# One-core cross-attention stack: a front packed in 112 rows, context parts stored by one stage and loaded by another, two rounded parts in the ternary stage, int8 scales sent early

**Profiler page.** The page is one execution under the profiler, slowest core; times in us unless marked ns, Lnnn a source line. Parts: engine busy times, 40 slices in busy tenths (PEclk is TensorE's granted clock), DMA queues, the critical chain, the costliest instruction groups (busy, mean ns, idle before and its releaser), DMA issues. The chain is left out here.

```text
span 4474.1 us, 80311 instructions
## 1 busy us (share of the span) xinstructions
PE 3898.4 (87%) x30658; PEld 3401.6 (76%) x30658; DVE 2552.3 (57%) x6020; ACT 2174.5 (49%) x3644; POOL 1490.5 (33%) x1049
## 2 busy tenths in 40 slices
PE   7999439997999899699999857599999999999977
PEld 5777328896777699578777734599999999999976
DVE  6878554444666444566666546355555555555545
ACT  6888313332444344477767623244444444444433
POOL 2333003331000033011111005466555655556532
PEclk9999759998999899799999988799999999999998
DMA  4333116550000132211111015210100110000002
GB/s 128 110 106 110 33 55 175 166 135 10 1 1 1 57 116 77 75 55 47 56 46 55 8 57 138 73 33 26 31 24 29 33 33 24 28 29 29 29 1 75
DMA packets 168197, 259.38 MB, mean 58 GB/s; under 512 B 75916, under 2 KB 141644, under 8 KB 159036
## 3 DMA queue, kind: packets, MB, share of 16 engines
q1 hardware_dynamic: 167820, 254.25, 19.1%
HBM read 236.25 MB, written 17.98 MB: 57 GB/s over the span
## 5 line engine op out<-in xcount | busy, mean ns | idle before, releaser
L695 DVE CUSTOM_DVE_ANT_0 xh_soft<-xh_s,xh_mask 128x500 f32<-128x500 f32 x768 | 486.9, 675 | 141.5 <-PE xh_s L607 136.1
L617 PE MATMUL xh_t<-tables,xh_soft 128*125 128x128 f32 x3072 | 408.4, 284 | 26.7 <-ACT xh_probsT L866 18.9
L617 PEld LDWEIGHTS xh_t<-tables,xh_soft 128*125 128x125 f32 x3072 | 367.2, 190 | 84.0 <-issue 40.1
L1360 DVE CUSTOM_DVE_ANT_0 xg_soft<-xg_s,xgw_mask 128x500 f32<-128x500 f32 x384 | 246.7, 677 | 283.0 <-PE xg_s L1270 281.7
L859 ACT ACTIVATE xh_soft<-xh_soft,xh_neg_max 128x1500 f32<-128x1500 f32 x256 | 393.6, 1541 | 21.7 <-DVE xh_neg_max L703 21.6
L866 ACT ACTIVATE xh_probsT<-xh_t 125x512 f32<-125x512 f32 x640 | 338.4, 598 | 94.1 <-PE xh_t L617 94.1
L893 POOL TENSOR_TENSOR xh_ctx_low<-xh_ctxT,xh_ctx_high 128x1000 fp32r<-128x1000 f32 x90 | 209.9, 2346 | 452.0 <-ACT xh_ctx_high L846 448.4
L1414 ACT ACTIVATE xg_soft<-xg_soft,xg_neg_max 128x1500 f32<-128x1500 f32 x128 | 198.1, 1548 | 331.5 <-DVE xg_neg_max L1364 331.5
L1459 POOL TENSOR_TENSOR xg_soft<-xg_soft,xg_recip 128x1500 f32<-128x1500 f32 x128 | 344.0, 2688 | 10.0
L1294 PE MATMUL xg_o<-xg_probsT,xg_values 125*128 125x224 f32 x1536 | 301.3, 352 | 6.3 <-ACT xg_probsT L1421 5.3
L1294 PEld LDWEIGHTS xg_o<-xg_probsT,xg_values 125*128 125x128 f32 x1536 | 285.8, 190 | 6.9 <-ACT xg_probsT L1421 5.6
(11 more groups left out here) (515 smaller groups left out, 10699.2 us busy)
## 6 DMA issues: line engine op xcount, KB each, us to landing
xh_ctxT<-ctxT SPq DMA_DIRECT2D x32, 1500.0 KB, 7.3
xh_values<-ctx SPq DMA_DIRECT2D x16, 1500.0 KB
x_ctxT<-ctxT SPq DMA_DIRECT2D x16, 1500.0 KB, 22.3
x_ctx_rows<-ctx SPq DMA_DIRECT2D x16, 1500.0 KB
xgw_raw<-ctxT SPq DMA_DIRECT2D x48, 500.0 KB, 4.0
f1b_weight<-f_weights SPq DMA_DIRECT2D x32, 448.0 KB, 4.6
xh_mask<-mask_BxSxS_ff SPq DMA_DIRECT2D x32, 328.1 KB
f1b_wgu<-f_wgu SPq DMA_DIRECT2D x33, 256.0 KB, 2.7
```

What stands on the lines that cost most here:

```text
L617: mm = pe.transpose(bank[0:KC, i * 128:(i + 1) * 128], soft[m % 8][:, n * KC:(n + 1) * KC], ident)
L695: v.tensor_tensor_reduce(soft[m % 8][:, j * THIRD:(j + 1) * THIRD], bank[:, 0:THIRD], add, 1.0, -3.0e38, ALU.add, ALU.max, tops[g % 2][:, ...
L1360: v.tensor_tensor_reduce(soft[m % 3][:, cols], bank[:, 0:THIRD], mask[:, cols], 1.0, -3.0e38, ALU.add, ALU.max, tops[m % 2][:, j:j + 1]).t ...
```

**Starting point.**

| what | before |
|---|---|
| time, median of 3 | 4493.96 us (4483.81 to 4494.68) |
| span of the profiled execution | 4474.1 us (its own time is not among the three) |
| TensorE matmul busy | 3898.4 us, 87% |
| TensorE weight load busy | 3401.6 us, 76% |
| VectorE / ScalarE / GpSimd busy | 57% / 49% / 33% |
| HBM read / written | 236.25 MB / 17.98 MB, 57 GB/s over the span |

**Computes.**

```python
# pair 0: 16-head attention on the raw context (no projections), int8 feed-forward (704 wide)
# pair 1: linear attention, then a transformer block (32 heads of 128, 4 key heads, rotary,
#         causal over the 56 rows) whose feed-forward has 32 experts, top 8, and a shared one
# pair 2: 16-head attention, int8 q and o weights, projected keys and values,
#         then the ternary feed-forward:
xn = layernorm(x)
h = relu(xn @ ternary(W_fc).T) ** 2              # 256 -> 1024
y = rms_norm(h) @ ternary(W_proj).T              # 1024 -> 256
# pair 3: grouped attention (16 query heads, 4 key heads of 128, normed queries and keys),
#         then 8 experts, top 2, and a shared one
```

**Patch.** Four parts. The front of the transformer block packs its rotary tables, keys, queries and probabilities as 2 x 56 = 112 rows instead of 2 x 64 = 128. The second 16-head stage stores the high and low parts of every sequence's context to DRAM, and the grouped stage loads those parts in place of the raw context and no longer splits it. The ternary stage keeps its weights, which the rounded format holds exactly, as fp32r, and splits its activations in two parts, so each float32 product becomes two fp32r ones. The int8 stage sends the scales of each weight as soon as they are known, and waits for them where they are first used.

```diff
@@ second 16-head stage (kind == 2): store the parts @@
                 for b in range(B):
+                    if b + 1 < B or kind == 2:
+                        sy.wait_ge(s["low_done"], 3 * b + 3)
                     if b + 1 < B:
-                        sy.wait_ge(s["low_done"], 3 * b + 3)
                         sy.dma_start(ctxT[:, :, :], w["ctxT"][b + 1]).then_inc(s["ctx_in"], 16)
+                    if kind == 2:
+                        for i, part in enumerate((ctx_high[0], ctx_low[0])):
+                            sy.dma_start(w["parts"][i, b], whole(part[:, :, :])).then_inc(s["parts_out"], 16)
                     context_here(b + 1)
...
+                                a.wait_ge(s["parts_out"], 32 * b)
                         a.activation(ctx_high[0][:, :, cols], ctxT[:, :, cols], ACT.Copy).then_inc(s["high_done"], 1)
@@ grouped stage: load them @@
-                def third(n):
-                    b, j = n // 3, n % 3
-                    sy.dma_start(raw[:, :, :], w["ctxT"][b][:, :, j * THIRD:(j + 1) * THIRD]).then_inc(s["ctx_in"], 16)
+                def third(b, j):
+                    cols = slice(j * THIRD, (j + 1) * THIRD)
+                    sb.filled(sy, ("k", b - 1, 1, j, 1))
+                    sb.filled(sy, ("v", b - 1, 1, j, 1))
+                    for i, part in enumerate((ctx_high, ctx_low)):
+                        sy.dma_start(whole(part[:, :, cols]), w["parts"][i, b][:, :, cols]).then_inc(s[f"parts_in{j}"], 16)
...
                     if b:
-                        pe.wait_ge(s["low_done"], 3 * b - 3 + j + 1)
+                        pe.wait_ge(s[f"parts_in{j}"], 32 * b)
...
-                        a.activation(ctx_high[:, :, cols], raw[:, :, :], ACT.Copy).then_inc(s["high_done"], 1)
...
-                        g.tensor_tensor(ctx_low[:, :, cols], raw[:, :, :], whole(ctx_high[:, :, cols]), ALU.subtract).then_inc(s["low_done"], 1)
@@ ternary stage @@
-                                for k in range(2):
-                                    mm = pe.matmul(bank[:, :], lns[u % 2].xnT[:, k, :], fcT[:, k, i * 512:(i + 1) * 512],
-                                                   start=(k == 0), stop=(k == 1))
+                                pairs = [(part[u % 2][:, k, :], fcT[:, k, i * 512:(i + 1) * 512]) for part in (xn_high, xn_low) for k in range(2)]
+                                for k, (lhsT, rhs) in enumerate(pairs):
+                                    mm = pe.matmul(bank[:, :], lhsT, rhs, start=(k == 0), stop=(k == 3))
...
-                                mm = pe.matmul(bank[:, 0:D], hiddenT[u % 2][:, n, :], projT[:, n, :], start=(n == 0), stop=(n == 7))
+                                for part in (hid_high, hid_low):
+                                    mm = pe.matmul(bank[:, 0:D], part[u % 2][:, n, :], projT[:, n, :], start=(n == 0 and part is hid_high),
+                                                   stop=(n == 7 and part is hid_low))
...
+                        v.tensor_tensor(xn_low[u % 2][:, :, :].rearrange("p k n -> p (k n)"), bank[:, 0:D],
+                                        whole(xn_high[u % 2][:, :, :]).rearrange("p k n -> p (k n)"), ALU.subtract).then_inc(copied, 1)
...
+                            v.tensor_tensor(hid_low[u % 2][:, at, :], bank[:, :].rearrange("p (j n) -> p j n", j=4),
+                                            whole(hid_high[u % 2][:, at, :]), ALU.subtract).then_inc(copied, 1)
@@ front of the transformer block @@
+                v.memset(outT[:, :, :, :], 0.0).then_inc(s["made"], 1)
...
-                                    mm = pe.matmul(bank[:, h * 128:(h + 1) * 128], weight[:, k, at:at + HD], in_T[u % 2][:, k, :],
+                                    real = in_T[u % 2][:, k, :].rearrange("p (b q) -> p b q", b=2)[:, :, 0:SQ]
+                                    mm = pe.matmul(bank[:, h * TOK_TILE:(h + 1) * TOK_TILE], weight[:, k, at:at + HD], real,
                                                    start=(k == 0), stop=(k == 1))
...
-                            pe.matmul(bank[:, :], values[u % 2][:, n % 4 * HD:(n % 4 + 1) * HD], probsT[n % 2][:, :], start=True,
+                            pe.matmul(bank[:, 0:4 * TOK_TILE], values[u % 2][:, n % 4 * HD:(n % 4 + 1) * HD], probsT[n % 2][:, :], start=True,
                                       stop=True).then_inc(filled, 1)
@@ int8 stage @@
-                sy.wait_ge(s["down_ints"], 1)
-                sy.dma_start(w["scales"].rearrange("(k p) -> p k", p=128), w_scale[:, :],
-                             allow_slow_non_contiguous=True).then_inc(s["stored"], 16)
-                sy.wait_ge(s["stored"], 16)
...
-                sy.wait_ge(s["stored"], 48)
+                for i, (first, last, columns, dst, arrived) in enumerate(((0, NU, WIDE, up_all, "up_scales"), (NU, NU + 2, D, down_all, "down_scales"))):
+                    cols = slice(128 * first, 128 * first + columns)
+                    sy.wait_ge(s["scaled"], i + 1)
+                    sy.dma_start(w["scales"][cols].rearrange("(k p) -> p k", p=128), w_scale[:, first:last],
+                                 allow_slow_non_contiguous=True).then_inc(s["stored"], 16)
+                    sy.wait_ge(s["stored"], 16 * (i + 1))
+                    sy.dma_start(dst[:, :], w["scales"][cols].unsqueeze(0).to_broadcast([128, columns])).then_inc(s[arrived], 16)
```

More of the change, by code:

```diff
@@ L26 @@
 SLOT = 64
+TOKENS = B * SQ
+TOK_TILE = 2 * SQ
 KC = 125
@@ L48, in constants @@
     c[:, C_ADD0:C_ADD0 + SQ] = np.where(keep, 0.0, -10000.0)
-    c[:, C_ADD1:C_ADD1 + SQ] = np.where(keep, 0.0, -1e9)
+    c[:, C_ADD1:C_ADD1 + SQ] = np.where(np.arange(SQ)[None, :] <= (p % SQ)[:, None], 0.0, -1e9)
     inv = 1.0 / np.float32(10000.0) ** (np.arange(0, 128, 2, dtype=np.float32) / np.float32(128))
@@ L545, in _ @@
                         rest(b + 1)
+                if kind == 2:
+                    sy.wait_ge(s["parts_out"], 32 * B)
             @block.tensor
@@ L895, in head_attention, with grouped_queries @@
         st.reset()
-def grouped_queries(nc, core, w, early, kept, queries_dram, parts, raw, ctx_high, ctx_low, mask):
+def grouped_queries(nc, core, w, early, kept, queries_dram, parts, ctx_high, ctx_low, mask):
     with ExitStack() as ctx:
         st = Stage(nc, ctx, "xq", "v made var_ready rstd_ready xn_ready w_high w_low squared summed norm_ready scaled "
-                                  "q_high q_low stored0 stored1 ctx_in high_done low_done padded mask_in " + bank_sems("s", 4) + " " + bank_sems("t", 4), side="right")
+                                  "q_high q_low stored0 stored1 ctx_in padded mask_in " + bank_sems("s", 4) + " " + bank_sems("t", 4), side="right")
         s = st.sem
@@ L940, in _ @@
                 kept.begin(sy)
+                for i, part in enumerate((ctx_high, ctx_low)):
+                    sy.dma_start(whole(part[:, :, :]), w["parts"][i, 0]).then_inc(s["ctx_in"], 16)
                 early.wait(sy)
-                for j in (1, 2):
-                    sy.wait_ge(s["low_done"], j)
-                    third(j)
                 for u in range(PAIRS):
@@ L1130, in grouped_plan @@
         sums = {0: make("KS", 0), 1: make("KS", 1), 2: make("KS", 2), 3: []}[i % 4]
-        context = [(op, (b + 1, i - 3)) for op in "HB"] if 3 <= i <= 5 and b + 1 < B else []
         plan += [("S", m), ("E", m), ("N", m)] + [("T", m - 2)] * (m > 1) + keys + sums + rows
-        plan += [("Y", m // 16 - 1)] * (m % 16 == 2 and m > 16) + [("W", (m - 3) // 2)] * (m > 2 and m % 2 == 1) + context
+        plan += [("Y", m // 16 - 1)] * (m % 16 == 2 and m > 16) + [("W", (m - 3) // 2)] * (m > 2 and m % 2 == 1)
     m = 8 * B
@@ L1144, in grouped_attention @@
         parts = {name: [weights.sb(f"{name}_{part}", [128, 2, 512], F32R) for part in ("high", "low")] for name in ("wk", "wv")}
-        raw = weights.sb("raw", [128, 2, THIRD])
         ctx_high, ctx_low = (weights.sb(n, [128, 2, SK], F32R) for n in ("ctx_high", "ctx_low"))
         mask = weights.sb("mask", [128, SK])
-        grouped_queries(nc, core, w, early, kept, queries_dram, parts, raw, ctx_high, ctx_low, mask)
+        grouped_queries(nc, core, w, early, kept, queries_dram, parts, ctx_high, ctx_low, mask)
         early.end()
@@ L1209, in _ @@
                 for b in range(B - 1):
-                    if b:
-                        sy.wait_ge(s["low_done"], 3 * b)
-                    third(3 * b + 3)
+                    third(b + 1, 0)
                     sb.filled(sy, ("s", 8 * b + 3, 2))
                     queries(b + 1, 0)
-                    for j in (1, 2):
-                        sy.wait_ge(s["low_done"], 3 * b + j)
-                        third(3 * b + 3 + j)
+                    third(b + 1, 1)
+                    third(b + 1, 2)
                     sb.filled(sy, ("s", 8 * b + 7, 2))
@@ L1500, in ffn_int8 @@
     with ExitStack() as ctx:
-        st = Stage(nc, ctx, "f0", "load stored v up_ints down_ints q_ready var_ready rstd_ready xn_ready "
```

(48 more changed lines are left out.)

77 lines of the change are left out of this document (31 added, 46 removed).

**Estimate beforehand.** TensorE was taken to set the time in three of the four places, a chain of waits in the int8 stage. The terms -22 - 10 + 3 - 8 = -37 us gave 4456 us, range 4422 to 4482 us.

**After the run.** The kernel now needs 1.8% less time.

The changed kernel takes 4411.22 us (median of 4 runs, 4405.48 to 4413.98) against 4492.97 us before (4 runs, 4483.81 to 4494.68): a ratio of 0.9824, with a 95% interval of 0.9804 to 0.9843.

A forecast was written before the change was run, and what follows sets the result against it.

The forecast's parts named there:

- The ternary stage: Ternary stage: two fp32r products per float32 one, first product 30.9 to about 25 us, second 29.0 to about 38: +3 us.
- The grouped attention: Grouped stage: nearly all of TensorE's 25.6 us idle time waiting for GpSimd's low parts goes: -22 us.
- The front: Front of the transformer block: query products gain nothing, weighted sums fall 8.5 us, VectorE steps shorten, one clearing added: -10 us.
- The int8 stage: Int8 stage: the scales' way through DRAM is most of a wait; sending them early gives back about 8 us.
- The strongest way to the other side: Second 16-head stage: 49 MB of stores delay loads some 4 us per sequence, grouped loads arrive late: about 4520 us.

**Why the prediction was wrong.**

The direction was right, the size was not: the change saves 82 us, 37 us was forecast. The main cause of the measured outcome is waits that the change took away in the grouped stage, 31 us in the attention and 14.5 us in making its queries, and next to it 17.5 us of the ternary stage, where TensorE's products got cheaper. Of the 45 us between forecast and result, some 20 us are the ternary stage, which was forecast to get slower, 14.5 us the queries, which were not in the sum, and 9 us the attention.

- **The ternary stage (forecast +3 us, measured -17.5 us) is where the argument failed first.** The step was to price an fp32r product by the length of its record, 295 ns at 256 columns and 389 ns at 500. Records of successive products overlap: they are 280 ns long, and the next one starts 120 ns later. The rows they came from were three groups of products that alternate, so that the groups' busy times overlap as well. The interval between starts is what a product costs in a stream of them: 120 ns at 256 columns, so that the pair which replaces a float32 product costs 240 ns, against 430 ns. The table by stretch for one tile shows it without any estimate: 29.0 us of TensorE time on the second layer before, 17.9 us after, where 38 us were forecast; on all the rest that goes through the stage's score banks 38.1 us before and 27.7 us after. With the ternary part alone the stretch was 55.0 us against 72.6 us. In the stretch TensorE's busy time fell by 20 us; the stage gained 17.5 us, because its waits for VectorE's normalised tile and for remainders grew by about 3 us. When VectorE normalised the next tile first, another 9 us went.
- **The query stage (not in the sum, measured -14.5 us) was left out.** The prediction looked at the split only where TensorE waits for it. In this stage SyncE's queue waited for it: two loads of raw context, each held until GpSimd had subtracted the part before, stood ahead of the stores of finished queries, and the stage ends when 16 MB of stores have landed. With all of the split put back but with its input loaded early, so that the queue waits for no part of the split, the stage stayed at 113.1 us, next to 112.3 us after the change and 127.0 us before. So it was the order in the queue and not the work.
- **The grouped attention (forecast -22 us, measured -31 us) was right in its mechanism and small in its size.** Of the 25.6 us of waits for the low parts 22 us were forecast to go, and all went. The term also left out what a stop costs beside its wait: TensorE stopped 30 times, the product behind the first one then started 0.22 us later and not 0.12 us, and TensorE's busy time in the stage fell by 6.6 us (1456.8 to 1450.2 us) with the same number of products; that this is the price of the stops fits an estimate of 7.5 us, but no run tests it alone. With the same split work put back on ScalarE and GpSimd for nobody's use, the stretch stayed at 1534.9 us: the work is free, the dependency was not.
- **The front (forecast -10 us, measured about -12 us) was right in its size, in part by luck.** The step was that query products gain nothing and the weighted sums 8.5 us. The query products took 128.2 us at 128 columns and 130.4 us at 112, so a narrower moving tile saved nothing there. The weighted sums gave 6.7 us (68.0 to 61.3 us). The scores, whose stationary tile got narrower (63.7 to 58.0 us), and the transposes of the probabilities (40.1 to 35.7 us) gave another 10 us that the sum did not have, and 3.5 us of clearing went off. With the front alone changed the kernel took 4479.44 us against 4492.43 us.
- **The int8 stage (forecast -8 us, measured about -8 us) was right.** VectorE's wait before the first row of `x` fell from 15.5 to 9.3 us, and the scales sent early alone give a ratio of 0.9983 (0.9969 to 0.9997).
- **The strongest way to the other side did not happen.** The 49 MB stored in the second 16-head stage cost nothing that can be seen: that stage took 770.5 to 775.5 us with the stores and 771.6 to 773.7 us without them. The loads, now double, left no wait of TensorE for the parts.

**What to carry to other kernels.**

Price a pipelined product by the interval between starts, or by the busy time of all products of a tile counted together, never by the length of a record or by one of several groups that alternate. When work is removed, look for everything that waits on its result, the DMA queue included: a queue that is served in order makes unrelated transfers behind it wait, and that cost stands in no row of the engines. Work on an engine with slack can be free while the wait for it is not, which putting the work back for nobody's use tells apart.

**What the runs showed of the hardware.**

- On TensorE one fp32r product of 256 columns starts every 0.12 us, and a float32 one takes 0.43 us. Two rounded products are thus a little over half of the float32 one, also at 512 columns (0.47 against 0.86 us).
- Behind a wait of 1.19 us the second product started 0.22 us after the first, the third 0.12 us after the second.
- With 128 x 128 stationary tiles, records of 56, 112 and 128 moving float32 columns all cost 124 to 127 ns of busy time (63.7/512, 130.4/1024, 128.2/1024 us); making the stationary tile 112 wide brought the first of these to 113 ns (58.0/512).
- Stores in pieces of 256 bytes held the DMA engines over 80% busy at 205 to 214 GB/s; in runs of 8 KB they were 58% busy at 240 GB/s.
